# Routing of the expert layer moved into the attention layer's slots, with normalized rows kept in place of tokens

## The edit

Norm, transposes, scores, choice and sort of block n get slots 3n + 19 to 3n + 25 of the attention pipeline, which has 41 slots in place of 40 before its end; what falls behind the end (choice and sort of the last blocks) stands between the first expert tiles. The first group's scatter is spread over slots 35 to 40 of GpSimd; the second group's remains behind the boundary. ScalarE writes the normalized rows over x, after a DMA has copied the tokens to DRAM (`kept`); another DMA per group brings them back ahead of the additions. The scores are taken from float32 rows and weights, without the split into a high and a low part, and the comparisons of a block are two instructions where they were eight. The split of the experts' last rows of weights also moves into attention slots, as does the routing's table data.

```diff
+            LN, XN, RT, SCORES, SELECT, WEIGHTS = 19, 20, 22, 23, 24, 25
+            LATE = A1["end"]
...
+            def sp_keep(sp, n):
+                sp.wait_ge(attn.residual, 2 * n + 2)
...
+                sp.dma_start(kept[g.index][:, BT * n - g.t0:BT * n - g.t0 + BT, :], x[:, BT * n:BT * n + BT, :])\
+                    .then_inc(S.kept, 16)
...
             def act_xn(act, n):
+
                 act.wait_ge(S.ln_rs, n * (BT + 2) + BT + 2)
+                act.wait_ge(S.kept, 16 * n + 16)
+                plain(act)
                 for j in range(BT):
-                    nc.scalar.activation(R.xn[:, BT * n + j, :], x[:, BT * n + j, :], ACT.Identity,
...
+                    nc.scalar.activation(x[:, BT * n + j, :], x[:, BT * n + j, :], ACT.Identity,
+                                         bias=R.nmr[:, j:j + 1], scale=R.rs[:, 1, j:j + 1]).then_inc(S.xn, 1)
...
-            def v_rT(dve, n, c):
-                dve.wait_ge(S.rT_hi, n * NC + c + 1)
-                nc.vector.tensor_tensor(R.rT_lo[:, n % 2, c, :], ps[6 + c][:, :],
-                                        R.rT_hi[:, n % 2, c, :].bitcast(F32), ALU.subtract).then_inc(S.rT_lo, 1)
...
                     for c in range(NC):
-                        hi, lo = (t[:, n % 2, c, j * P:(j + 1) * P] for t in (R.rT_hi, R.rT_lo))
-                        gh, gl = (w[:, c * NEXP:(c + 1) * NEXP] for w in (wg_hi, wg_lo))
-                        pe.matmul(o, hi, gh, start=(c == 0), stop=False)
-                        pe.matmul(o, hi, gl, start=False, stop=False)
-                        mm = pe.matmul(o, lo, gh, start=False, stop=(c == NC - 1))
+                        mm = pe.matmul(o, R.rT[:, c, j * P:(j + 1) * P], wg[:, c * NEXP:(c + 1) * NEXP],
+                                       start=(c == 0), stop=(c == NC - 1))
...
+                nc.vector.tensor_tensor(R.gt[:, :, :, :], other, mine, ALU.is_gt)
+                nc.vector.tensor_tensor(R.eq[:, :, :, :], other, mine, ALU.is_equal).then_inc(S.gate, 1)
...
+            def p_scatter(pool, g, tokens):
                 rows_known(pool, g)
                 pool.wait_ge(setup.cleared, 16 * CLEARS)
...
+                for t in tokens:
                     for k in range(2):
                         nc.gpsimd.indirect_dma_start(
                             xs[g.index][:, :], bass.IndirectOffsetOnAxis(ap=R.rows[:, k, t:t + 1], axis=0),
-                            R.xn[:, t, :], None).then_inc(S.scattered[g.index], 16)
+                            x[:, t, :], None).then_inc(S.scattered[g.index], 16)
+
+            def sp_back(sp, g):
+                sp.wait_ge(S.scattered[g.index], 32 * g.nt)
+                if g.index > 0:
+                    sp.wait_ge(S.back, 16 * g.index)
+                sp.dma_start(x[:, g.t0:g.t0 + g.nt, :], kept[g.index][:, :, :]).then_inc(S.back, 16)
...
+            def late_slots(i):
+
+                slot, odd = divmod(i + 2, 2)
+                slot += LATE
+                return [slot] if not odd and slot <= 3 * (NB - 1) + WEIGHTS else []
...
+            def early_scatter(s):
+
+                g, k = GROUPS[0], s - (3 * GROUPS[0].blocks[-1] + WEIGHTS + 1)
+                n = -(-g.nt // (LATE - s + k))
+                return range(g.t0 + min(k * n, g.nt), g.t0 + min(k * n + n, g.nt)) if k >= 0 else []
+
+            def p_route(pool, s):
+                for n in at(s, LN):
+                    p_ln(pool, n)
+                if early_scatter(s):
+                    p_scatter(pool, GROUPS[0], early_scatter(s))
...
                 for i in range(-2, SORTED + 2):
+                    for s in late_slots(i):
+                        pe_route(pe, s)
                     if tile_live(i):
...
             def p_all(pool):
-                for n in range(1, NB):
-                    p_ln(pool, n)
-                for g in GROUPS:
-                    p_scatter(pool, g)
+                for g in GROUPS[1:]:
+                    p_scatter(pool, g, range(g.t0, g.t0 + g.nt))
...
             def sp_all(sp):
...
                 for i in range(-3, SORTED + 6):
+                    for g in GROUPS:
+                        if i == g.s0 + 12:
+                            sp_back(sp, g)
                     if tile_live(i + 3):
                         sp_load(sp, i + 3)
...
-            FIRST, END = -4, 3 * NP + 16
+            FIRST, END = -4, 3 * NP + 17
...
+            def run(eng, engine):
+                slot = dict(pe=pe_slot, act=act_slot, dve=v_slot, pool=p_slot, sp=sp_slot)[engine]
+                first = -2 if engine in ("dve", "pool") else FIRST
                 for s in range(first, END):
-                    if s == END - 1 and between:
-                        between()
                     slot(eng, s)
...
+                    after.layer["route"][engine](eng, s)
```

More of the change, by code:

```diff
@@ L115, in build @@
         wff_lo = weights_with_tail("wff_lo", 3)
+        with ExitStack() as under:
+            under.enter_context(nc.sbuf_tensor("under_rT", [P, NC * E + E], F32))
+            rT = under.enter_context(nc.sbuf_tensor("m_rT", [P, NC, BN], F32))
         wat_hi = sb("wat_hi", [P, NC * (W0 + E)], F32R)
+        with ExitStack() as under:
+            under.enter_context(nc.sbuf_tensor("under_compared", [P, NC * E + E], F32))
+            compared = under.enter_context(nc.sbuf_tensor("m_compared", [P, 2, BT, NEXP, NEXP], F32))
         wat_lo = sb("wat_lo", [P, NC * (W0 + E)], F32R)
@@ L167, in build @@
         xs = [nc.dram_tensor(f"sorted_in{g.index}", [g.ns * P, E], F32, kind="Internal").ap() for g in GROUPS]
+        kept = [nc.dram_tensor(f"kept{g.index}", [P, g.nt, E], F32, kind="Internal").ap() for g in GROUPS]
         ys = [nc.dram_tensor(f"sorted_out{g.index}", [g.ns * P, E], F32, kind="Internal").ap() for g in GROUPS]
@@ L856, in attention, with attention_pairs @@
             return layer
-        def attention_pairs(region):
+        def attention_pairs(region, after):
             R = region
@@ L1014, in pe_qkT @@
                     pe.wait_ge(S.o_sb, av_before(3 * n + 2))
+                after.layer["rT_read"](pe, 3 * n + 2)
                 for j in range(BT):
@@ L1156, in pe_av @@
                         pe.wait_ge(S.o_sb, n)
+                    after.layer["scores_read"](pe, 3 * n + 15)
                 pr = R.probs[n % 2][:, v]
@@ L1366, in sp_slot @@
                     sp_stacks(sp, n)
[L1368 removed]
+            def run(eng, engine):
+                slot = dict(pe=pe_slot, act=act_slot, dve=v_slot, pool=p_slot, sp=sp_slot)[engine]
+                first = -2 if engine in ("dve", "pool") else FIRST
                 for s in range(first, END):
[L1370 to L1371 removed]
                     slot(eng, s)
[L1374 to L1375 removed]
+                    after.layer["route"][engine](eng, s)
+            return dict(run=run, ln=S, end=END, v_ln=v_ln, p_ln=p_ln, av_before=av_before)
         def first_ln(eng, engine, old, new):
@@ L1657, in sorted_experts @@
             S.rT_ps = ctx.enter_context(nc.semaphore("m_rT_ps"))
-            S.rT_hi = ctx.enter_context(nc.semaphore("m_rT_hi"))
-            S.rT_lo = ctx.enter_context(nc.semaphore("m_rT_lo"))
+            S.rT_sb = ctx.enter_context(nc.semaphore("m_rT_sb"))
+            S.kept = ctx.enter_context(nc.semaphore("m_kept"))
+            S.back = ctx.enter_context(nc.semaphore("m_back"))
             S.scores_ps = ctx.enter_context(nc.semaphore("m_scores_ps"))
@@ L1689, in sorted_tile, with at, count_before, bank @@
                 return rows[g.index][(i - g.s0) * P:(i - g.s0 + 1) * P, :]
+            LN, XN, RT, SCORES, SELECT, WEIGHTS = 19, 20, 22, 23, 24, 25
+            LATE = A1["end"]
+            def at(slot, offset):
+                n, rest = divmod(slot - offset, 3)
+                return [n] if rest == 0 and 0 <= n < NB else []
+            def count_before(slot, offset):
+                return sum(3 * n + offset < slot for n in range(NB))
+            def bank(slot):
+                return ps[4] if slot < LATE else ps[3]
+            def scores_read(pe, slot):
+                if count_before(slot, SCORES) > 0:
+                    pe.wait_ge(S.gate, (count_before(slot, SCORES) - 1) * NGATE + 1)
+            def rT_read(pe, slot):
+                if count_before(slot, RT) > 0:
+                    pe.wait_ge(S.rT_sb, count_before(slot, RT) * NC)
+            def sp_keep(sp, n):
+                sp.wait_ge(attn.residual, 2 * n + 2)
+                if n > 0:
+                    sp.wait_ge(S.kept, 16 * n)
+                g = max((g for g in GROUPS if g.t0 <= BT * n), key=lambda g: g.t0)
+                sp.dma_start(kept[g.index][:, BT * n - g.t0:BT * n - g.t0 + BT, :], x[:, BT * n:BT * n + BT, :])\
+                    .then_inc(S.kept, 16)
             def v_ln(dve, n):
@@ new lines, in pe_rT @@
+            def pe_rT(pe, n, c, slot):
+                if c > 0:
+                    pe.wait_ge(S.rT_sb, n * NC + c)
+                else:
+                    pe.wait_ge(S.xn, n * BT + BT)
```

(178 more changed lines are left out.)

186 lines of the change are left out of this document (56 added, 130 removed).

## The computation

```python
x = x + _L0_attn_ref(_layernorm(x), ...)
x = x + _L0_ffn_ref(_layernorm(x), ...)
x = x + _L1_attn_ref(_layernorm(x), ...)      # 16 query heads on 4 key/value heads, causal
x = x + _L1_ffn_ref(_layernorm(x), Wg, W1, W2, W3)

def _L1_ffn_ref(x, Wg, W1, W2, W3):           # 8 experts, two chosen per token
    scores = jnp.einsum('btd,ed->bte', x, Wg)
    topk_s, topk_i = jax.lax.top_k(scores, 2)
    probs = jax.nn.softmax(topk_s, axis=-1)
    onehot = (topk_i[..., None] == jnp.arange(8)).astype(x.dtype)
    w = jnp.einsum('btk,btke->bte', probs, onehot)
    for e in range(8):
        h = jax.nn.silu(x @ W1[e].T) * (x @ W2[e].T)
        y = y + w[..., e:e+1] * (h @ W3[e].T)
    return y
```

## The kernel as it stood

| | us |
|---|---|
| median of three runs | 1214.1 (1213.07 to 1215.42) |
| profiled execution, its own time | 1219.28 |
| span of the profile | 1217.6 |
| TensorE matmul busy | 985.1 (81%) |
| VectorE busy | 678.3 (56%) |
| ScalarE busy | 493.8 (41%) |
| GpSimd busy | 412.5 (34%) |

### Profiler output for the unedited kernel

How to read it: one execution, slowest core, us unless ns; L and a number is a source line. 1 busy time by engine, 2 the same in 40 slices (tenths; PEclk the granted TensorE clock), 3 DMA queues, 4 the chain that set the end, 5 groups by cost and what they waited for, 6 DMA issues and landing times.

```text
span 1217.6 us, 22914 instructions
## 1 busy us (share of the span) xinstructions
PE 985.1 (81%) x7533; PEld 827.7 (68%) x7572; DVE 678.3 (56%) x1655; ACT 493.8 (41%) x1062; POOL 412.5 (34%) x540
## 2 busy tenths in 40 slices
PE   3789999999989999999997788886751279979920
PEld 2567777777767888888886666555651268868820
DVE  4578888888754544444533566557833034446723
ACT  2165656555564333333323355333310045535510
POOL 5245454545333000000002566324274700034145
PEclk8799999999999999999998679795555679989965
DMA  6766666666712600000000565401022323346534
GB/s 223 177 174 163 178 156 181 152 184 152 187 36 98 257 1 1 1 0 0 1 1 11 142 145 140 113 2 31 1 95 89 120 95 117 118 134 200 170 104 130
DMA packets 110462, 130.30 MB, mean 107 GB/s; under 512 B 11974, under 2 KB 101580, under 8 KB 110284
## 3 DMA queue, kind: packets, MB, share of 16 engines
q1 hardware_dynamic: 93004, 102.22, 30.9%
q0 software_dynamic: 6144, 16.79, 4.6%
q10 hardware_dynamic: 11232, 10.23, 2.5%
HBM read 64.04 MB, written 64.49 MB: 106 GB/s over the span
## 4 chain that ended last, share of the span: by engine, by line
PE 58%; DVE 13%; issue 7%; another core or an unknown queue 5%; DMA 5%; POOL 4%; ACT 4%; SPq 2%; POOLq 0%; DVEq 0%; ACTq 0%
PE bank L1524 5%; PE bank L1525 5%; PE bank L1526 5%; PE bank L1952 3%; DVE a_negm L635 3%; PE bank L240 3%; PE bank L291 2%; PE bank L241 2%; PE bank L242 2%; PE bank L1585 2%; PE bank L1587 2%; PE bank L1588 2%; PE bank L344 2%; PE bank L1954 2%
## 5 line engine op out<-in xcount | busy, mean ns | idle before, releaser
L635 DVE TENSOR_REDUCE a_negm<-bank 128x2 f32<-128x512 f32 (+1 forms) x192 | 123.0, 681 | 17.8 <-PE bank L291 17.1
L509 ACT ACTIVATE a_prob<-bank 128x512 f32<-128x512 f32 x192 | 104.3, 595 | 65.0 <-PE bank L323 64.9
L2032 POOL DMA_INDIRECT m_yg<-sorted_out,m_rows x64 | 60.8, 950 | 171.2 <-DMA sorted_out<-m_y 123.9
L1524 PE MATMUL bank<-f_xF_hi,wff_hi 128*128 128x512 f32 x256 | 102.6, 401 | 0.9 <-DVE f_hf L1547 0.9
L1526 PE MATMUL bank<-f_xF_hi,wff_lo 128*128 128x512 f32 x256 | 101.3, 396 | 0.0
L1525 PE MATMUL bank<-f_xF_lo,wff_hi 128*128 128x512 f32 x256 | 101.2, 395 | 0.0
L1547 DVE TENSOR_TENSOR f_hf<-bank,f_sg 128x512 f32<-128x512 f32 x64 | 44.2, 691 | 96.4 <-PE bank L1526 76.1
L1970 DVE TENSOR_TENSOR m_h<-bank,m_sg 128x176 f32<-128x176 f32 (+1 forms) x156 | 35.5, 270 | 109.3 <-ACT m_sg L1961 97.5
L755 POOL TENSOR_SCALAR_AFFINE_SELECT a_prob<-a_prob 128x1024 f32<-128x1024 f32 x64 | 68.6, 1095 | 43.4 <-ACT a_prob L509 43.0
L1539 ACT CAST f_h_hi<-f_hf 128x512 fp32r<-128x512 f32 x64 | 39.8, 622 | 95.0 <-DVE f_hf L1547 95.0
L1900 POOL DMA_INDIRECT sorted_in<-m_xn,m_rows x64 | 62.1, 970 | 31.2 <-issue 19.1
(11 more groups left out here) (246 smaller groups left out, 2996.2 us busy)
## 6 DMA issues: line engine op xcount, KB each, us to landing
scr<-a_split SPq DMA_DIRECT2D x96, 256.0 KB, 2.5
a_Q<-scr SPq DMA_DIRECT2D x64, 192.0 KB, 3.4
a_K<-scr SPq DMA_DIRECT2D x64, 192.0 KB, 4.4
m_xt<-sorted_in SPq DMA_DIRECT2D x78, 128.0 KB
sorted_out<-m_y ACTq DMA_DIRECT2D x78, 128.0 KB
sorted_in<-f_zeros SPq DMA_DIRECT2D x12, 768.0 KB, 9.5
pair<-b_split SPq DMA_DIRECT2D x16, 256.0 KB, 3.1
out<-x_res SPq DMA_DIRECT2D x32, 128.0 KB
```

The source lines that it names most:

```text
L509: nc.scalar.activation(o, src, ACT.Exp, scale=float(HD) ** -0.5).then_inc(S.exps, 1)
L635: nc.vector.tensor_reduce(R.negm[:, p, j, heads[0]:heads[0] + n], ps[bank][:, :].rearrange("p (h k) -> p h k", h=n), axis=AX.X, op=ALU.max ...
L1524: pe.matmul(o[:, :], wh, xh, start=(c == 0), stop=False)
```

## On the chip

Run time went up by 0.67%.

The changed kernel takes 1221.82 us (median of 10 runs, 1218.62 to 1226.72) against 1214.37 us before (10 runs, 1212.80 to 1218.02). The ratio is 1.0067, 95% interval 1.0048 to 1.0085: slower by some 8 us (6 to 10). 1157 us (1132 to 1184) had been predicted.

What follows compares the result with a forecast made beforehand. The prediction took a serial stretch of routing and scatters between attention and experts, most engines nearly idle, as the bound. It summed 1214 - 60 + 8 = 1162 us, with the hold perhaps partly hidden: likeliest 1157, range 1132 to 1184.

Steps and rivals of the forecast that it cites:

- attention grows by 20 us: Attention's end: routing adds 55 to 60 us of VectorE work, mostly in idle time; attention lengthens 20 us, ending near 850.
- VectorE's busy share of 21.7 us in 30: In attention: VectorE was taken as busy for 21.7 of 30 us, leaving idle time for most of the added routing.
- The start of the experts: After attention: first scatter starts some 20 us before attention's end and takes 40 us; experts start near 880, gaining 60 us.
- Late routing steps and the copies back: Around the expert tiles: late routing and copies back, 2 MB each in the loads' queue, should cost 5 to 10 us.
- The hold of the second scatter: On expert tiles: the 40 us second scatter holds them, about 30 us lost in both kernels; if partly hidden, 25 us less.
- The gathers' tail: At the kernel's end, after 1165 us: the gathers' tail of about 53 us stays.
- The way to the slower side that the prediction named: VectorE and scatter holds lengthen attention over 70 us, copies stall loads: near 1225 us; chance of slower 0.04.

## Looking back

### Why the prediction was wrong

The main cause first. The routing was put into slots of the attention pipeline that had little idle time, and that in short waits, because there the pipeline was already running empty. Attention ended 68.4 us later (891.0 us in place of 822.5), and the experts took 19.3 us longer; that ate the 85.7 us by which the way from attention's end to the first expert matmul became shorter (117.2 us before, 31.5 after). With the choice of the experts alone left out (3.1 us of VectorE per block) the kernel took 1195.3 us, 23.8 us less than the changed one by their ratios to the kernel before; with seven eighths of the scores left out as well (3.0 us of TensorE per block) 1182.5 us, another 12.1 us. Five of the eight choices, 15.6 us of VectorE, stand before attention's last addition to x; without them attention's last stretch, from the first to the last of these additions, was 15.3 us shorter.

**The step that failed: attention grows by 20 us, because most of the routing's 55 to 60 us on VectorE fits into idle time.** It grew by 63.8 us between its first and last addition to x (75.5 to 139.2), and its first addition came 4.7 us later. VectorE's busy share of 21.7 us in 30 was read from the middle of attention. The routing of block n begins in slot 3n + 19, behind the block's other steps; in the trace of the changed kernel the last projection is at 773 us and the first scores are at 779, so nearly all routing comes after the projections, where the last blocks of the kernel before follow each other by 6 to 7 us. In that kernel TensorE was busy for 11.7 of 13 us there, and VectorE's idle time came in waits of 0.5 to 2.8 us for a result of another engine. What runs there is a chain from engine to engine, and each engine takes its work in order: the choice stands on VectorE between attention's row maximum, division and addition, the tanh on ScalarE in front of the exponentials, scores and transposes on TensorE in front of attention's products. The blocks came to 20 us, with VectorE busy for 12.05 and TensorE for 16.1 of 21 us: no engine was full, the order was. The Trainium skill (PSUM — Partial Sum Buffer, Engine vs sequencer instructions) calls the queues of ScalarE, VectorE and GpSimd "strict FIFO" and says that TensorE's matmuls complete in program order. The trace agrees: in the changed kernel the exponentials start right behind the tanh, 7.0 us after the block's addition (836.41 and 829.38 us), with the tanh left out 1.3 us after it (832.84 and 831.55). TensorE's wait of 6.43 us did not end with that but became one of 5.19 us, for a VectorE step behind the choice, and the block stayed at 19 to 20 us.

Of the 63.8 us, 28.4 went with the choice and seven eighths of the scores (15.3 and 13.1), and 7.6 with the first scatter (put back behind attention by itself). Those were measured in separate or stacked runs, so they add up only roughly. About 28 us remain and were not taken apart: in the trace the sort of the first group on VectorE is 5.9 us, the split of the last weight rows 5.3 us (1.76, 1.22 and 2.29), and the rest is norms, transposes, copies, and TensorE's clock. That clock was granted at 0.66 to 0.67 of full speed from 809 to 850 us, between its levels of 1.2 and 2.4 GHz, while TensorE did 13.6 to 16.1 us of work in 20 or 21; before, from 802 to 815 us, it was granted at 1.00, with 11.7 us of work in 13. The clock alone does not make the blocks long: with the choice and seven eighths of the scores left out, one block (801.67 to 814.46 us) ran at a granted clock of 1.00 and still took 12.8 us.

**The start of the experts, expected 60 us earlier at 880 us, came 17 us earlier, at 922.5.** From attention's end to the first expert matmul 30 us had been expected (850 to 880), and it was 31.5: that part held, and what was missing is attention's end. The first scatter did start inside attention, but at 859.8 us, only 24 us earlier than before. It took 54 us from first to last issue in place of 40, because GpSimd waits in between for the norms of the last two blocks. Starting it inside attention was right all the same: with it put back behind the boundary the kernel took 1236.4 us, and the first expert matmul came at 937.4.

**Late routing steps and the copies back, expected to cost 5 to 10 us, cost 19.** From the first expert matmul to the last tile's store it took 226.0 us before (939.68 to 1165.65) and 245.3 us after (922.45 to 1167.75). With the copies back left out it took 241.2, and the kernel was 3 to 5 us faster, within that term. With choice and scores left out it took 236.0: choice, scores and sort of the last blocks have to be through before the second scatter, which started 16.5 us later than before (953.2 against 936.7) although the first one had started 24 us earlier. The remaining 6 us or so were not taken apart.

**The hold of the second scatter, expected at 30 us in both kernels, was there in both.** The experts were held from 965 to 998 us after, and for most of 949 to 982 before. The gathers' tail of about 52 us stayed, as forecast (51 after).

By the profiles, then: the experts start 17.2 us earlier, take 19.3 us longer to finish, and the tail is 0.9 us shorter, +1.2 us, as the spans say (1217.6 and 1218.8). The medians lie 7.5 us apart: the profiled execution of the kernel before (1219.28 us) is longer than each of its ten timed runs, that of the changed kernel (1220.6 us) among its faster ones, so some 6 us of the difference stand in neither stage above. The way to the slower side that the prediction named, attention longer by over 70 us through VectorE and the scatter's holds and the copies stalling the loads, at 1225 us, is nearly what happened, with other weights: the scatter in attention accounts for 7.6 us and the copies for 3 to 5, while scores on TensorE, which it did not name, count like the choice on VectorE. It had been given a chance of 4 in 100, on the strength of a busy share from another stage.

### What to carry to other kernels

Before work is moved into another stage's gaps, look at the slots in which it will really stand, by their times and not by the stage's mean: here the work of the last blocks landed in the drain of a software pipeline, where the gaps were waits of a chain and went when something was put into them. With engines that take their work in order, an inserted step that sits ahead of a chain step can cost its full length (15.6 us of choices cost 15.3 us of attention), and taking away one of the waits it causes may only show the next one, as the run without the tanh did. What can be asked of such a move beforehand is how long a block takes where the pipeline runs empty, and how much work per block is added to the longest path through all the engines.

### What the runs showed of the hardware that was not expected

While GpSimd issues the scatters' indirect DMAs back to back, other engines at times stand for some 10 to 30 us although everything that the profile shows them waiting for is done. The chain of waits of the changed kernel, in the second scatter:

```profile
965.37 9.05 another core or an unknown queue
974.46 4.15 another core or an unknown queue
978.66 4.88 another core or an unknown queue
983.59 13.29 another core or an unknown queue
```

That this follows the scatter was seen by moving it: a stop of 12.6 us on VectorE and 10.1 us on ScalarE, inside attention, was there with the scatter in those slots and not with the scatter behind them. The four other kernels with the scatter in those slots have it too, at 10.8 to 12.7 us on VectorE in one or two waits. The kernel before has one of 29.56 us (899.79 to 929.35 us), which ends some 5 us after the last issue of the first scatter.

In each of these stops the engine whose wait the profile cannot explain is about to read a result of TensorE, whose rows end long before. In the kernel before, VectorE's copy of the scores starts at 929.37 us, and the last matmul of scores is this one:

```profile
899.79 29.56 another core or an unknown queue
...
900.79 0.35 PE L1759 MATMUL bank<-wg_hi,m_rT_lo 128*128 128x8 f32 x1
```

In the changed kernel's stop inside attention, the last of the matmuls that VectorE's addition at 876.95 us needs ends at 869.80 in the profile. Waits of TensorE for ScalarE and VectorE, and of VectorE for ScalarE, end within 0.2 us meanwhile. The profile models the ends of matmuls, so whether TensorE itself was held or only its signal came late is not shown.

The page lists one candidate for the cause, loads of instructions over the same DMA engines:

```profile
q8 instruction: 47, 0.77, 0.3%
```

The Trainium skill (Runtime: NRT & Kernel Launch, Instruction fetch mechanics) says that engines refill their instruction memory in blocks of 16 KiB by a DMA queue of their own. The trace agrees with the size: 0.77 MB in 47 packets, 16.4 KB each. But the stops are not shown to be waits for such a block, and the traces speak against it: from 899 to 931 us before, and from 862 to 884 and 963.6 to 1008 us after, the profile's DMA view has packets of the data queues and none of the two instruction queues (q8 and q14). The cause stays open.
